# Block kernel on eight cores: other work on the opening's engines, another order of the cross queries' parts, and the experts' first products in three reduced-precision passes

**Trace summary.** How to read it: one execution, slowest core, us unless ns; L and a number is a source line. 1 busy time by engine, 2 the same in 40 slices (tenths; PEclk the granted TensorE clock), 3 DMA queues, 4 the chain that set the end, 5 groups by cost and what they waited for, 6 DMA issues and landing times.

```text
span 239.4 us, 5648 instructions; the slowest of 8 cores (233.3 to 239.4 us)
## 1 busy us (share of the span) xinstructions
PE 205.0 (86%) x2106; PEld 133.1 (56%) x2106; DVE 166.8 (70%) x529; ACT 121.2 (51%) x204; POOL 85.3 (36%) x173
## 2 busy tenths in 40 slices
PE   6666989497998987979979799799899999999980
PEld 6553556353655554546645466456655675756670
DVE  7959346744668775677777677218789289899894
ACT  2344032425356863757747466786666714355221
POOL 5898008962111354232544222503322022202203
PEclk9999566556679997999999979999999999999996
DMA  4553005041252221120201100000000000000101
GB/s 136 127 133 102 15 0 137 22 119 30 50 204 42 103 64 42 29 80 8 58 19 40 42 8 3 14 0 4 0 4 0 0 1 0 4 0 0 47 1 44
DMA packets 15332, 10.36 MB, mean 43 GB/s; under 512 B 2126, under 2 KB 14920, under 8 KB 15304
## 3 DMA queue, kind: packets, MB, share of 16 engines
q1 hardware_dynamic: 13912, 9.20, 14.1%
q10 hardware_dynamic: 1392, 0.79, 1.2%
HBM read 3.71 MB, written 0.52 MB: 18 GB/s over the span
## 4 chain that ended last, share of the span: by engine, by line
PE 59%; DVE 22%; ACT 5%; issue 4%; DMA 4%; ACTq 2%; POOL 2%; SPq 1%; DVEq 0%; POOLq 0%
PE ps L1596 12%; PE ps L1784 10%; PE ps L1721 7%; DVE rowmax L1228 6%; PE ps L1916 5%; DMA xq_op<-q_parts 4%; PE ps L1732 3%; PE ps L1865 3%; PE ps L1680 3%; PE ps L1587 3%; PE ps L1694 2%; PE ps L1951 2%; ACTq L879 2%; PE ps L1727 2%; PE ps L1817 1%
## 5 line engine op out<-in xcount | busy, mean ns | idle before, releaser
L1228 DVE TENSOR_REDUCE rowmax<-ps 128x3 f32<-128x384 f32 (+1 forms) x128 | 68.9, 559 | 38.5 <-PE ps L1694 37.0
L906 ACT ACTIVATE probs<-ps 128x768 f32<-128x768 f32 (+1 forms) x64 | 51.7, 812 | 41.2 <-PE ps L1732 40.9
L1694 PE MATMUL ps<-identb,masks 64*128 64x128 bf16 x256 | 40.7, 243 | 0.0
L1732 PE MATMUL ps<-identb,masks 64*128 64x128 bf16 x256 | 37.0, 234 | 0.0
L1721 PE MATMUL ps<-q_op,k_op 64*128 64x256 bf16 x64 | 20.2, 315 | 6.3 <-DMA xq_op<-q_parts 3.6
L1680 PE MATMUL ps<-k_op,q_op 64*128 64x256 bf16 x64 | 21.2, 332 | 4.8 <-DVE rowmax L1228 4.8
L1694 PEld LDWEIGHTS ps<-identb,masks 64*128 64x128 bf16 x256 | 23.3, 109 | 1.3
L1916 PEld LDWEIGHTS ps<-w_ffn,hT 128*128 128x128 f32 x144 | 19.1, 191 | 7.1 <-issue 5.3
L995 ACT ACTIVATE silu_a<-ps,w_ffn 128x512 f32<-128x512 f32 x17 | 11.6, 683 | 21.1 <-PE ps L1596 21.1
L1732 PEld LDWEIGHTS ps<-identb,masks 64*128 64x128 bf16 x256 | 21.0, 105 | 1.4
L1916 PE MATMUL ps<-w_ffn,hT 128*128 128x128 f32 x144 | 20.0, 279 | 0.1
(11 more groups left out here) (219 smaller groups left out, 464.0 us busy)
## 6 DMA issues: line engine op xcount, KB each, us to landing
w_ffn<-w_experts SPq DMA_DIRECT2D x3, 579.0 KB, 4.2
xq_op<-q_parts SPq DMA_DIRECT2D x24, 64.0 KB, 2.1
q_op<-q_parts SPq DMA_DIRECT2D x12, 64.0 KB, 2.0
q_op<-q_parts SPq DMA_DIRECT2D x6, 128.0 KB, 2.4
k_op<-k_parts SPq DMA_DIRECT2D x6, 128.0 KB, 2.6
wmlp_all<-w_mlp SPq DMA_DIRECT2D x3, 172.0 KB, 2.6
k_op<-k_parts SPq DMA_DIRECT2D x7, 64.0 KB, 2.0
xk_op<-silu_a SPq DMA_DIRECT2D x6, 64.5 KB
```

What stands on the lines that cost most here:

```text
L906: act.activation(probs[:, four % 2, 2 * (n % 2):2 * (n % 2) + 2, 0:width], ps[:, 2 * (n % 2):2 * (n % 2) + 2, 0:width], ACT.Exp).then_inc( ...
L1228: dve.tensor_reduce(rowmax[:, g % 2, :, column_of(h)], scores, AX.X, ALU.max).then_inc(s_max.sem, 1)
L1694: last = pe.matmul(blocks, mask_q[own_rows(h), s], unit_columns(h), start=False, stop=s == 1, skip_group_check=True)
L1732: last = pe.matmul(blocks, mask_k[own_rows(h), s], unit_columns(h), start=False, stop=s == 1, skip_group_check=True)
```

**Timings so far.**

| what | value |
|---|---|
| measured time, median of 2 runs | 246.86 us (244.94 to 248.77) |
| the profiled execution's own time | 241.18 us |
| span of its slowest core (the page is this core's) | 239.4 us |
| spans of the eight cores | 233.3 to 239.4 us |
| mean granted TensorE clock of the cores | 0.899 (slowest core) to 0.940 |
| PE busy | 205.0 us, 86% |
| DVE busy | 166.8 us, 70% |
| ACT / POOL busy | 121.2 us, 51% / 85.3 us, 36% |
| PE share of the chain that ended last | 59% (DVE 22%) |
| records of the first products of the experts, 128x512 f32 (L1596) | x36 and x40, two for each product |

**Reference program.**

```
B, S, SE, H, NH = (1, 256, 256, 128, 16)      # x is (32, 256, 128)
def L0_attn(x, enc, scorer):                  # x is layer-normalised first
    residual = x
    q, k, v = split(layer_norm(x, g1, b1) @ c_attn_w + c_attn_b, 3)
    a = attn_core(q, k, v, causal)            # 16 heads of 8
    x = merge(a) @ attn_proj_w + attn_proj_b + residual
    residual = x
    q = layer_norm(x, gx, bx) @ q_attn_w + q_attn_b
    k, v = split(enc @ x_kv_w + x_kv_b, 2)
    a = attn_core(q, k, v, scorer bias, tril(k=2))
    x = residual + merge(a) @ x_proj_w + x_proj_b
    h = gelu(layer_norm(x, g2, b2) @ fc_w + fc_b)
    return x + h @ mlp_proj_w + mlp_proj_b
def L0_ffn(z):                                # z is layer-normalised first
    shared = swiglu(z @ sw1 + sb1) @ sw2 + sb2
    cw = top-2 of softmax(z @ gate_w + gate_b), others zero
    routed = sum over 8 experts e of cw[e] * (swiglu(z @ rw1[e] + rb1[e]) @ rw2[e] + rb2[e])
    return shared + routed
x = x + layernorm(L0_attn(layernorm(x)))
x = x + layernorm(L0_ffn(layernorm(x)))
```

**Modification.**

1. The opening. The clears of `v_st` and `xv_st` and the fill of `xq_op` go from GpSimd to ScalarE; the normalisation of the second pair's input goes from GpSimd to VectorE; VectorE's statistics of the residual come after the second piece's parts; the normalised residual `norm_y` of ScalarE is cut into single tiles and spread over later heads.
2. Unused matmuls. The full-height 128x512 matmul behind each opening query head is replaced by one on 64 rows, those that the head itself does not use, issued ahead of the head's own matmuls. Four full-height ones are added behind the opening heads, two behind each of two transposes of maxima; four f32 ones are taken out.
3. Cross queries. The low part is computed ahead of the next maxima's parts on GpSimd, and its DMAs are issued ahead of `max_rows` instead of behind it.
4. Experts. GpSimd splits the first weights into `w1_hi` (rounded to float32r) and `w1_lo` (the rest) in attentions 4 to 6; `zT` is split in the same way by ScalarE and VectorE. Each first product is then three float32r matmuls (lo·hi, hi·hi, hi·lo) instead of one f32 matmul, which the profile records as two instructions.

The diff, with the declarations of signals, the layout of the split operands' memory and the renumbered counts left out:

```diff
...
+        def sb_over(name, shape, home):
+            return nc.alloc_sbuf_tensor_at(name, shape, F32R, offset=home)
+        w1_hi, w1_lo = sb_over("w1_hi", [128, NE + 1, 256], q_home), sb_over("w1_lo", [128, NE + 1, 256], k_home)
+        z_hi = sb_over("z_hi", [128, PAIRS, NT], v_home)
+        z_lo = sb_over("z_lo", [128, PAIRS, NT], v_home + PAIRS * NT * 4)
...
-        WARM_START, WARM_HEAD = 10, 1
+        WARM_START, WARM_KEYS = 10, 4
         LAST = ATTENTIONS - 1
...
             bulk(1, w_ffn[:], w_experts)
-            sp.wait_ge(filled.sem, XQ_FILLED)
+            sp.wait_ge(act_filled.sem, XQ_FILLED)
             max_rows(4)
...
                 cross_part(xq.mid, g - 2, 1)
+                cross_part(xq.lo, g - 2, 2)
                 max_rows(2 * g + 2)
-                cross_part(xq.lo, g - 2, 2)
                 if g < 4:
...
+            def split_weights(first, last):
+                pool.wait_ge(loaded_wide.sem, WIDE)
+                pool.wait_ge(*st_ps.done(UNITS - 1))
+                for n in range(first, last):
+                    pool.tensor_copy(w1_hi[:, n], w1[:, n]).then_inc(w1_split.sem, 1)
+                    pool.wait_ge(*w1_split.part(n, 1))
+                    pool.tensor_tensor(w1_lo[:, n], w1[:, n], w1_hi[:, n].bitcast(F32), ALU.subtract).then_inc(w1_split.sem, 1)
...
             input_rstd(LAST_PIECE)
-            second_input()
-            fill(v_st[:, 1], 0.0)
-            fill(xv_st[:], 0.0)
-            assert FILLED[0] == VALUES_FILLED
+            pool.wait_ge(*sk.lo.done(1))
             fill(q_op[:, B2ND].bitcast(F32), 0.0)
...
             three_parts(pool, bias_parts, key_bias, key_res, bias_split)
-            for j in range(PAIRS):
-                fill_slot(flat(xq_op[:, j]), 1)
-            assert FILLED[0] == XQ_FILLED
             pool.wait_ge(loaded_out.sem, OUT)
-            for j in range(PAIRS):
-                add_bias(y_all[:, pair_tiles(j)], bo, y_ready.done(j), yb_ready)
             three_parts(pool, b2_parts, b2, b2_res, b2_split)
             for g in range(1, LAST):
                 if 2 <= g < UNITS + 2:
                     cross_input(g - 2)
                     middle_part(pool, xq, xqf, xqr, xq_parts, g - 2, place(g)[2], T)
+                    low_part(pool, xq, xqr, xq_parts, g - 2, place(g)[2], T)
                 elif g >= UNITS + 2:
                     mlp_input(g - UNITS - 2)
                 maxima_parts(pool, max_round(g + 1, 0))
+                if g >= UNITS:
+                    split_weights(3 * (g - UNITS), 3 * (g - UNITS) + 1)
+                if g <= PAIRS:
+                    add_bias(y_all[:, pair_tiles(g - 1)], bo, y_ready.done(g - 1), yb_ready)
                 if 2 <= g < UNITS + 2:
-                    low_part(pool, xq, xqr, xq_parts, g - 2, place(g)[2], T)
                     add_bias(h1[:, tiles(g - 2)], bxo, n_cross.out.done(g - 2), h1b_ready)
                 elif g >= UNITS + 2:
                     add_bias(h2[:, tiles(g - UNITS - 2)], bmlp, n_mlp.out.done(g - UNITS - 2), h2b_ready)
+                if g >= UNITS:
+                    split_weights(3 * (g - UNITS) + 1, 3 * (g - UNITS) + 3)
                 maxima_parts(pool, max_round(g + 1, 1))
...
-            def norm_y(j):
-                normalise(y_all[:, pair_tiles(j)], x_all[:, pair_tiles(j)], (tiny[:, 1, j], tiny[:, 6, j]), y_nb.done(j), y_ready)
+            def norm_y(j, b):
+                tile = slice(NB * j + b, NB * j + b + 1)
+                normalise(y_all[:, tile], x_all[:, tile], (tiny[:, 1, j, b:b + 1], tiny[:, 6, j, b:b + 1]), y_nb.done(j), y_ready)
+            def clear(m):
+                act.activation(m, cols[:, ZERO:ZERO + 1].to_broadcast([128, m.shape[-1]]), ACT.Identity).then_inc(act_filled.sem, 1)
+            def fill_bias_slots(j):
+                act.wait_ge(slots_set.sem, 4)
+                words = flat(xq_op[:, j]).bitcast(F32)
+                act.activation(words, slot_value[:, 1].bitcast(F32).to_broadcast([128, words.shape[-1]]), ACT.Identity
+                               ).then_inc(act_filled.sem, 1)
...
                 copy_out(zT_of(j)[:], ps[:, Z_BANK[j], :], zT_ps.done(j), zT_sb)
+                copy_out(z_hi[:, j], zT_of(j)[:], zT_sb.done(j), z_split)
...
             act.activation(first_slot[:], cols[:, ZERO:ZERO + 1], ACT.Identity)
+            clear(v_st[:, 1].rearrange("p t h c -> p (t h c)"))
+            clear(xv_st[:].rearrange("p t h c -> p (t h c)"))
             act.wait_ge(loaded_first.sem, FIRST)
...
             by_head(1, wx, 1)
+            for j in range(PAIRS):
+                fill_bias_slots(j)
             act.wait_ge(enc_ps.sem, 1)
...
-            exps(0, 0, 1)
+            exps(0, 0, 2)
             maxima_out(1)
-            norm_y(A)
-            exps(0, 1, 4)
-            maxima_out(2)
-            norm_y(B2ND)
-            exps(0, 4, 8)
+            for n in range(2, H // 2):
+                exps(0, n, n + 1)
+                if n == 4:
+                    maxima_out(2)
+                elif n > 4:
+                    norm_y(A, n - 5)
+            norm_y(A, NB - 1)
             for g in range(1, LAST):
...
                 exps(g, 5, 8)
+                if g == 1:
+                    for b in range(NB):
+                        norm_y(B2ND, b)
...
                 dve.wait_ge(*rstd_x.done(p))
+                if p == LAST_PIECE:
+                    dve.wait_ge(*x1T_ps.done(p - 1))
                 for b in range(own.start, own.stop):
...
+            def low_input(j):
+                dve.wait_ge(*zT_sb.done(j))
+                dve.wait_ge(*z_split.part(j, 1))
+                dve.tensor_tensor(z_lo[:, j], zT_of(j)[:], z_hi[:, j].bitcast(F32), ALU.subtract).then_inc(z_split.sem, 1)
...
             key_fill(T)
+            first_input(LAST_PIECE)
+            zeros(max_parts[:])
+            ones(v_st[:, 1], (act_filled.sem, VALUES_FILLED))
+            ones(xv_st[:], (act_filled.sem, VALUES_FILLED))
+            first_parts(1)
             for j in range(PAIRS):
                 residual_statistics(j)
-            zeros(max_parts[:])
-            first_parts(1)
             maxima(0, HEADS)
             whole_maxima(0)
             maxima_parts(dve, 0)
-            ones(v_st[:, 1], (filled.sem, VALUES_FILLED))
-            ones(xv_st[:], (filled.sem, VALUES_FILLED))
             encoder_values()
...
+            low_input(A)
             normalise_context(LAST)
...
             gated(A, NE - 1)
+            low_input(B2ND)
             router_logits(B2ND)
...
+            def in_three(out_, n, side, j, own):
+                w = slice(side * 128, side * 128 + 128)
+                pe.wait_ge(*w1_split.done(n))
+                pe.wait_ge(*z_split.part(j, 1))
+                pe.matmul(out_, w1_lo[:, n, w], z_hi[:, j, own], start=True, stop=False)
+                pe.matmul(out_, w1_hi[:, n, w], z_hi[:, j, own], start=False, stop=False)
+                pe.wait_ge(*z_split.done(j))
+                return pe.matmul(out_, w1_hi[:, n, w], z_lo[:, j, own], start=False, stop=True)
...
                     pe.wait_ge(*silu.done(up_before(turn)))
-                by_feature(up_bank(turn, 0), w1[:, n, 0:128], zT_of(j)[:], a_ps)
+                in_three(up_bank(turn, 0), n, 0, j, slice(0, NT)).then_inc(a_ps.sem, 1)
             def up_b(j, n):
                 turn = j * EXPERTS + n
                 if turn >= 2:
                     pe.wait_ge(*hidden.done(up_before(turn)))
-                by_feature(up_bank(turn, 1), w1[:, n, 128:256], zT_of(j)[:], b_ps)
+                in_three(up_bank(turn, 1), n, 1, j, slice(0, NT)).then_inc(b_ps.sem, 1)
...
                 pe.wait_ge(*silu.done(turn - 2 + half))
-                by_feature(up_bank(turn - half, 0)[:, own], w1[:, NE, 0:128], zT_of(B2ND)[:, own], last_a)
+                in_three(up_bank(turn - half, 0)[:, own], NE, 0, B2ND, own).then_inc(last_up_ps.sem, 1)
                 pe.wait_ge(*hidden.done(turn - 2 + half))
-                by_feature(up_bank(turn - half, 1)[:, own], w1[:, NE, 128:256], zT_of(B2ND)[:, own], last_b)
+                in_three(up_bank(turn - half, 1)[:, own], NE, 1, B2ND, own).then_inc(last_up_ps.sem, 1)
...
+            all_masks = masks[:].rearrange("p n s c -> p (n s c)")
+            def query_beside_unused(n):
+                query_waits(n)
+                if n == 0:
+                    pe.wait_ge(*v_sb.done(1))
+                elif n == HEADS:
+                    pe.wait_ge(sq.f.sem, 1)
+                rest, bank = own_rows(n + 1), 0 if n % 2 else CTX_BANK if n < HEADS else 3
+                pe.matmul(ps[:, bank, :], identb[rest], all_masks[rest], start=True, stop=True)
+                query_late(n)
+                query_early(n)
+                query_mask(n, 0)
+                query_mask(n, 1)
+            def unused_beside_maxima(r):
+                pe.wait_ge(*mT_sb.done(r - 1))
+                keep_warm(WAY_BANK, 2, identb[:], all_masks)
...
             input_T(LAST_PIECE)
```

(41 more changed lines are left out.)

**Forecast.** It took waits and half clock to bound the opening, the low part's DMA the cross attentions, and TensorE, with VectorE nearly full, the experts; 3.5 + 2 + 4 = 9.5 us from 246.9 gave 237.5 us, range 230 to 245.

**Effect.** New time over old: 0.934, so faster.

The changed kernel takes 226.32 us (median of 11 runs, 225.31 to 231.42) where the kernel before takes 246.03 us (median of 10, 241.38 to 249.49). The ratio is 0.934, with a 95% interval of 0.931 to 0.937. The forecast was 237.5 us, range 230 to 245. The span of the slowest core in the two profiles fell from 239.4 to 224.0 us, by 15.4 us.

The account below looks back on a forecast made before the run.

Parts of the forecast that it names:

- The opening: Ten heads behind 24 us: unused matmuls on the other half of the rows cost the head less; 3.5 us counted.
- the unused matmul ... fills the wait: Opening heads: the unused matmul, issued ahead of the head, fills TensorE's wait; 10 x 0.48 = 4.8 us if the clock holds.
- the loss of GpSimd's clears and of the second pair's normalisation: Opening: GpSimd loses its slow clears and the second pair's normalisation; named without a size of its own.
- the waits from 36 us on would stay: Opening: waits for VectorE and for DMAs from 36 us on stay, so 3.5 us is counted, not 4.8.
- The cross attentions: Four cross attentions: low part's DMA issued ahead of the maxima's saves roughly 0.5 us each, 2 us in all.
- The experts: 18 experts: three-pass float32r products for TensorE, busy all of the time; 4 us counted.
- its 7.7 us: Experts: six float32r passes take 1.29 us against 1.72 in f32, 0.43 us less for each of 18 experts.
- about half is realised: Experts: VectorE, busy 9.53 of 10 us, has little left, so 4 us of 7.7 is gained.
- The other side: Experts: float32r matmuls cost 0.43 us like an f32 record, 15 us more, 256.5 us; slower by over 2%: chance 0.10.

**Why the prediction was wrong.**

**The main cause.** The change made the kernel faster, from 246.03 to 226.32 us (ratio 0.934), where 230 to 245 us had been forecast, and most of it comes from the opening, through the work of the engines beside TensorE and not through the unused matmuls. With all of that work put back (GpSimd's clears, fills and normalisation, the order of VectorE and ScalarE) the kernel took 235.56 us, 7.3 to 10.6 us more than the changed one. What this work did to TensorE begins with a hold. Before, GpSimd filled large operands (1.8 to 1.9 us each) while VectorE had to cast the second sequence's queries and keys; two casts that take 0.28 us each took 2.66 and 1.97 us on the slowest core, and stood on the chain that ended last for 4.5 us. The first maxima waited for them: they started at 21.7 to 23.5 us on the eight cores, and at 18.3 to 20.2 us in the changed kernel. TensorE stood idle for 2.1 us at once, and the clock of the slowest core fell from 1.00 to 0.50 at 24 us. All eight cores had a clock of 0.50 to 0.58 from 42 to 54 us; in the changed kernel three had 0.50 to 0.55 there and the other five 0.78 to 1.00. The change gives part of the fills to ScalarE and lets GpSimd wait until the casts are over, so no cast is held.

With GpSimd's fills alone put back, and its wait taken out, the kernel took 234.18 us against 228.12 us for the changed kernel beside it; the difference is 5.2 to 6.1 us, by which executions are counted. In that run casts are held as well, 2.29 and 1.97 us long on its slowest core, but those of the first sequence, and the first maxima come later than they did before the change (24.1 to 25.0 us). So it shows that GpSimd's fills at the wrong time cost that much in the opening, with casts held again, but not at the same place. How much of the change's gain is the hold, and how much the rest of the engines' work, was not measured.

**The opening: right place, wrong lever, size too small.** The forecast took 3.5 us for the opening, and laid it to the unused matmuls that now run on the half of the rows that the head leaves free. The trace gains 9.9 us on the slowest core up to the fifth transposed copy of maxima, late in the second attention (74.4 to 64.5 us). With the unused matmuls alone as before the kernel took 229.0 us, an estimated 0.7 to 4.0 us more than the changed one, and the clock still held 1.00 from 24 to 30 us on every core. The best core reaches that copy 3 us earlier with the new ones (57.0 against 60.1 us), but the slowest, whose clock falls in either kernel, does not (64.5 against 64.7 us). The step that failed is "the unused matmul ... fills the wait": the wait itself went, since the casts were no longer held. The forecast had also named the loss of GpSimd's clears and of the second pair's normalisation, but put no price on it; two casts of 2.66 and 1.97 us, where others of the same shape take under 0.4 us, were there to be read in the trace.

The step that the waits from 36 us on would stay failed too. In the trace of before, ScalarE normalised four tiles of the residual at once, between the transposed maxima and the exponentials, and this stood on the chain twice:

```profile
45.58 1.54 ACT y_all L840 x4
...
56.95 1.16 ACT y_all L840 x3
```

The change spreads these tiles out. With ScalarE's old order alone put back the kernel took 0.8 to 1.9 us more, but every core, and not only the slowest, then had a clock of 0.50 to 0.60 from 36 to 48 us, and the cores made the fifth copy at 65.3 to 67.1 us instead of 57.7 to 64.2 us.

The Trainium skill, page "SBUF — State Buffer", section "SBUF: two separate sides", says of the port pair that VectorE and GpSimd share that it is "an exclusive lock, not a bandwidth split". The trace agrees: the casts of 2.66 and 1.97 us do not share with GpSimd's fills of 1.80 and 1.94 us but end 0.14 to 0.15 us behind them (19.23 and 21.12 against 19.08 and 20.98 us).

**The cross attentions: right, and a little small.** The forecast was 2 us, about one DMA issue for each of four attentions. Together the four now take 54.6 to 55.4 us where they took 56.4 to 58.3 us, 3.1 us less on the slowest core. With the low part of the cross queries put last again the kernel took 232.41 us, 4.1 to 7.4 us more; that run is worse than the kernel before in these attentions (57.4 to 60.3 us), as GpSimd's new weight splits stand ahead of the low part in two of them, so it gives the direction and not the size. What was left out is that TensorE's wait costs more than itself: in that run it was busy for 1.2 of 4 us, and in the 2 us behind them its clock was 0.50.

**The experts: the largest term, and 0.7 us in the measured pair.** A pass was taken as 0.215 us and measured 0.23 to 0.24 us, so that an expert takes 2.29 us instead of 2.61, 0.32 and not 0.43 us less. The forecast took half of its 7.7 us as realised, 4 us. At full clock, which all eight cores had from 160 to 210 us in the profiles of both kernels, the last part of the program, from the last exponentials to the end, gained 0.7 us on the slowest core (71.31 to 70.65). The step that failed is "about half is realised": VectorE is busy for 9.67 of 10 us there, and at the start of the second pair TensorE waits 0.8 us for the low half of the input. In later runs the clock of one die was cut in the experts. There the f32 products took 76.7 to 77.5 us for that part and the three passes 72.3 to 73.5 us, at mean clocks of 0.88 and 0.91, and with the products in f32 again the kernel took 231.76 us, 3.5 to 6.8 us more than the changed one is estimated to take. Where the clock is cut the term thus comes near the forecast's 4 us, for a reason that the forecast did not have: fewer passes make TensorE less of the limit there. That reason is argued from the two clocks, not tested apart. Too much for this term and too little for the opening in part cancelled in the forecast, which came nearer to the time than its steps did.

The Trainium skill, page "TensorE: Matmul & The Clock Gate", section "Seeing it yourself", describes a peak-current limiter that grants 13/16 of the clock, 0.8125. The traces agree with that level: 0.81 to 0.82 was the lowest clock in the experts on the four cores of one die with f32 products, while the other die had 1.00 up to 210 us.

**A stretch without a term.** From the thirteenth copy of maxima, at the end of the cross attentions, to the last exponentials the slowest core gained 1.7 us (35.32 to 33.57). The forecast had nothing there, and no run shows the cause. (Its sum, 246.9 less 9.5, is 237.4 us; 237.5 was recorded, which changes nothing.)

**The other side.** That a float32r matmul would cost as much as an f32 record (256.5 us) did not happen: 0.24 us against 0.43.

**What stays open.** How the 5.2 to 6.1 us of the fills divide between the clears that went to ScalarE and the new wait of GpSimd was not tried apart, nor was the hold of the second sequence's casts undone alone in the kernel before. The worth of the unused matmuls, 0.7 to 4.0 us, is not settled, because the changed kernel was not run on the same chip; on the slowest core up to the fifth copy the profiles show 0.2 to 0.5 us of it. What the three passes are worth in the kernel before, whose experts start later, was not tried either.

**What to carry to other kernels.**

Compare the same instruction at different times: a cast that takes 0.28 us once and 2.66 us beside a GpSimd fill is being held, and it can set when TensorE's first waits come and how long it then runs at half clock. Take away such a wait before filling it with unused work; here the engines' work was worth 7 to 11 us, and the new unused matmuls gained the slowest core 0.2 to 0.5 us up to the second attention. When a piece of work is put back alone, look whether it collides with the same instructions as before: here the fills put back held the first sequence's casts instead of the second's. And weigh a cut in matmul passes on cores whose clock is cut as well, as the slowest core sets the time: here the part with the experts gained 0.6 to 1.0 us at full clock and about 4 us on a die whose clock was cut, of which up to 1.7 us may be a deeper cut.

**What the runs showed of the hardware that was not expected.**

- A cast of VectorE can be held through several GpSimd instructions in a row: on core 7 of the kernel before it started at 15.35 us, while GpSimd normalised a tile, and ended at 20.02 us, 0.14 us behind the last of the three fills that followed (1.80, 0.95 and 1.80 us).
- With the experts in f32, all four cores of one die had a granted clock of 0.81 to 0.98 in the stretches of 10 us from 160 to 210 us, while the four of the other had 1.00.
- The cores of one run part early: in the changed kernel core 0 had a clock of 1.00 from 42 to 60 us and made the fifth copy of maxima at 59.4 us, while core 6 had 0.50 to 0.55 and made it at 64.5 us, with the same instructions on data of the same shape.
- A float32r matmul of 128x128 by 128x512 follows the one before it after 0.23 to 0.24 us, while an f32 one of this shape takes two records of 0.43 us.
